# The first block of an attention kernel: Q's and K's shuffles ahead of V's gather, two loads behind all three

## The edit

SyncE issues the first block's V gather and the load of `pk` behind the shuffles of slots 6 and 10 instead of ahead of the slots. GpSimd already waits for V's gather before it loads `wfc`; it now also waits for `wfc` to land (`dWF`) before it loads the third block's x.

```diff
@@ gpsimd_program, load_x
             if b == 2:
+                g.wait_ge(dWF, 16)
                 g.wait_ge(sDN, IDX[("K", 0, 7)] + 1)
@@ sync_program
-        gather_v(0)
-        s.dma_start(pk[:, :], dpk.ap()).then_inc(dPK, 16)
         for t in range(NSLOT):
...
             if t == 6:
                 s.wait_ge(sEV, EVN[IDX[("Q", 0, 7)]])
                 shuffle(Qs, QX, 0)
                 shuffle(Qs, QX, 1)
             if t == 10:
                 s.wait_ge(sEV, EVN[IDX[("K", 0, 7)]])
                 shuffle(Ks, KX, 0, 0, 4)
                 shuffle(Ks, KX, 0, 4, 4)
                 shuffle(Ks, KX, 1)
+                gather_v(0)
+                s.dma_start(pk[:, :], dpk.ap()).then_inc(dPK, 16)
             if 11 <= t <= 14:
                 store_v(t - 7)
```

## The computation

```python
# x: (16, 2048, 1024), 16 heads of 64
Q, K, V = ((x @ W.T).reshape(b, s, 16, 64) for W in (Wq, Wk, Wv))
scores = einsum('bshd,bstd->bsht', Q, K) / 8       # heads against heads, per token
attn = softmax(scores)
x = layernorm(x + einsum('bsht,bstd->bshd', attn, V).reshape(b, s, 1024) @ Wfc.T)
gf = global_net(x.mean(axis=1))
out = x
for _ in range(3):
    c = 0.1 + range * (0.7 * gf + 0.3 * coupling_net(out) - 0.5) * 2   # simplified
    out = out + c * twist(out)
x = layernorm(x + out)
```

## Baseline

| What | us |
|---|---|
| Time, median of 3 runs (1144.73 to 1145.0) | 1144.91 |
| The profiled execution's own time | 1143.47 |
| Span of its slowest core (8 cores: 1134.7 to 1141.6) | 1141.5 |
| TensorE busy in matmuls | 1014.8 (89%) |
| VectorE, ScalarE, GpSimd busy | 696.6, 781.0, 152.6 |
| TensorE's wait ahead of the first scores | 25.2 |
| K's six shuffles: first issue, time over which they were issued | 91.11, 23.54 |
| Issue of `wfc` and of the third block's x by GpSimd | 92.35, 92.86 |

### Its profile

How to read it: one execution, slowest core, us unless ns; L and a number is a source line. 1 busy time by engine, 2 the same in 40 slices (tenths; PEclk the granted TensorE clock), 3 DMA queues, 4 the chain that set the end, 5 groups by cost and what they waited for, 6 DMA issues and landing times.

```text
span 1141.5 us, 22054 instructions; the slowest of 8 cores (1134.7 to 1141.6 us)
## 1 busy us (share of the span) xinstructions
PE 1014.8 (89%) x5936; PEld 507.2 (44%) x5936; DVE 696.6 (61%) x1231; ACT 781.0 (68%) x2066; POOL 152.6 (13%) x337
## 2 busy tenths in 40 slices
PE   1963799999999999999999799999999999999852
PEld 0421355555555555555555443444343434343420
DVE  2210367667677776776777839193929292929395
ACT  0320577887778777887788757576767777777765
POOL 0000000000000000000001110141313140404053
PEclk9996899999999999999999999999999999999977
DMA  8979736659785575856656530114142323231235
GB/s 222 221 168 171 134 91 143 178 146 196 191 168 157 129 177 140 194 143 146 176 138 170 142 75 0 39 57 128 58 114 72 105 82 95 91 109 40 75 112 202
DMA packets 212899, 148.23 MB, mean 130 GB/s; under 512 B 132759, under 2 KB 190359, under 8 KB 211102
## 3 DMA queue, kind: packets, MB, share of 16 engines
q1 hardware_dynamic: 210414, 132.25, 44.2%
q0 software_dynamic: 2368, 14.58, 7.4%
HBM read 94.23 MB, written 50.37 MB: 127 GB/s over the span
## 4 chain that ended last, share of the span: by engine, by line
PE 64%; DVE 11%; issue 8%; DMA 5%; ACT 5%; SPq 5%; DVEq 1%; POOLq 0%; ACTq 0%; POOL 0%
PE D L342 44%; PE S L364 5%; DVE tmp L862 3%; PE S L259 2%; PE AV L287 2%; PE AV L364 2%; PE T L364 2%; SPq L1214 2%; PE T L272 2%; DMA KX<-Ks 2%; DVE Z L879 2%; DMA F<-wv 2%; ACT h L587 2%; PE X L380 1%; PE D L380 1%
## 5 line engine op out<-in xcount | busy, mean ns | idle before, releaser
L512 ACT ACTIVATE Pe<-S,nm 128x128 bf16<-128x128 f32 x512 | 180.9, 366 | 41.2 <-DVE nm L786 36.2
L342 PE MATMUL D<-xT,w 128*128 128x512 bf16 x768 | 184.4, 379 | 0.6
L342 PE MATMUL D<-wv,xT 128*128 128x512 bf16 x512 | 127.5, 399 | 35.0 <-DVE wv L917 28.1
L786 DVE TENSOR_REDUCE nm<-S 128x4 f32<-128x512 f32 x128 | 88.3, 690 | 115.0 <-PE S L259 114.4
L364 PE MATMUL S<-h,w 128*128 128x512 bf16 x384 | 116.1, 384 | 24.4 <-ACT h L587 23.9
L342 PE MATMUL D<-xT,wk 128*128 128x512 bf16 x512 | 121.8, 383 | 3.4 <-DVE wk L917 3.4
L342 PE MATMUL D<-wfc,attT 128*128 128x512 bf16 x512 | 123.1, 385 | 0.0
L342 PE MATMUL D<-xT,wq 128*128 128x512 bf16 x512 | 119.8, 380 | 0.0
L342 PEld LDWEIGHTS D<-xT,w 128*128 128x128 bf16 x768 | 74.2, 98 | 89.9 <-issue 2.9
L512 ACT ACTIVATION_READ_ACCUMULATOR Pe<-S,nm 128x1 f32 x512 | 104.0, 203 | 0.0
L796 DVE TENSOR_TENSOR Pn<-Pe,rl 128x512 bf16<-128x512 bf16 x128 | 88.7, 693 | 23.7 <-DVE rl L792 23.3
(11 more groups left out here) (134 smaller groups left out, 1723.3 us busy)
## 6 DMA issues: line engine op xcount, KB each, us to landing
xr<-xr SPq DMA_DIRECT2D x32, 512.0 KB, 5.7
s_scr<-s SPq DMA_DIRECT2D x32, 512.0 KB, 4.3
sL<-s_scr SPq DMA_DIRECT2D x28, 512.0 KB, 5.1
out<-oT SPq DMA_DIRECT2D x28, 384.0 KB, 4.5
V<-v_scr SPq DMA_DIRECT2D x128, 64.0 KB
QX<-Qs SPq DMA_DIRECT2D x32, 256.0 KB, 4.2
x_scr<-x1T SPq DMA_DIRECT2D x32, 256.0 KB, 3.1
xT<-x_scr SPq DMA_DIRECT2D x32, 256.0 KB, 5.5
```

Of the source, the lines that this page charges most:

```text
L342: mm = te.matmul(out, l, r, start=(k == 0), stop=(k == 7))
L512: ins = a.activation(Pe[u % 2][:, g * 128:(g + 1) * 128], S[u % 2][:, g * 128:(g + 1) * 128], AF.Exp, bias=nm[:, j:j + 1], scale=1.0, accu ...
L786: v.tensor_reduce(nm[:, j:j + 4], S[u % 2][:, :].rearrange("p (g t) -> p g t", g=4), AX.X, ALU.max, negate=True).then_inc(sNM, 1)
```

## Timing with the edit

Change in run time: -1.6%.

The changed kernel takes 1127.23 us (median of 4 runs, 1122.18 to 1129.81) against 1144.95 us: a ratio of 0.9839, 95% interval 0.9801 to 0.9877. The profiled execution took 1129.05 us. One of the four runs of a kernel further down, the one with the output weights alone beside the shuffles, fell into a slow state (1300.96 us, the cores of one die at a granted clock of 0.81 to 0.82) and is left out of its time and ratio.

The account below looks back on a forecast made before the run. It took the first block's stretch as bound by transfers and their order, not TensorE. The second block's Q would start near 114 instead of 133.2 us, a net gain of 15 to 20, likeliest 18: 1127 us, range 1120 to 1134.

Parts of the forecast that it names:

- TensorE's wait of 25.2 us: After the second block's first four V products: TensorE stands still from 93.5 until the first scores at 118.78 us.
- the gather's 13.7 us ahead of the shuffles: First block: V's gather, issued first, holds the queue for 13.7 us from 73.07, with Q's and K's shuffles behind it.
- the sharing with the loads: First block: the shuffles share the DMA engines with the output weights and third block's x, issued at 92.35 and 92.86.
- K's shuffles issued in about 5 us, scores straight after V's products: First block: K's six shuffles issued from about 78.3 to 83.5, landing near 89; scores can start near 94 us.
- The biases as a new wait: First block's softmax: packed biases, issued last, land near 103 us; VectorE waits for them before its first maximum.
- 10 to 11 us from the first maximum to the Q product: From softmax's start near 103 to the second block's first Q product near 114: 10 to 11 us, V products in advance.
- The gather at 0.86 us an issue: SyncE's queue: V's gather at 0.86 us an issue, issued from 83.5 to 97 and landing near 102 us.
- 2 to 3 us lost to early Q shuffles: While K is computed: early Q shuffles (1 MB) may slow the last K weights and x by 2 to 3 us.
- A net gain of 15 to 20 us, likeliest 18: Whole kernel: second block's first Q product near 114 instead of 133.2, kept by later slots; net 15 to 20 us.
- Loads one after the other, no later harm: Output weights run from near 103 to 121, before the first output product near 127; third block's x follows, needed much later.
- The feared 25 us of waiting: Strongest way to the other side: serial, crowded loads delay first output product and later V some 25 us, about 1150; slower 0.04.

## Looking back

### Why the prediction was right

**The cause.** The kernel became faster mainly because the output weights and the third block's x, 6 MB read, no longer run beside K's shuffles. With the old order of issues and only these loads held until the shuffles had landed, the kernel took 0.985 of the time before; with the new order and the loads beside the shuffles, 0.9976; with both, 0.9839. By the median of the eight cores' spans (the median core), which fell by 22.5 us, the loads held back were worth 16.3; the new order added some 6 us once the loads were out of the way, and 3.7 with the loads still beside the shuffles. K's six shuffles took 22.9 us to issue with 6 MB beside them, 17.2 with 4, 11.6 with 2 and 6.6 with none, and the first scores followed. That what is shared is the DMA engines is argued from their busy share, 0.93 to 1.06 while TensorE waited in the kernel before; the runs themselves only move the loads in time. The move on SyncE's queue gained mainly because GpSimd holds the weights until V's gather has landed: with the gather last, the loads came last too.

The Trainium skill, "DMA: Bandwidth & Descriptors", section "Issuing engines are not separate DMA queues", says that transfers issued by SyncE and GpSimd run on the same 16 DMA engines and interleave; the 6.6 to 22.9 us of SyncE's issues, with none to 6 MB of GpSimd's loads beside them, agree. Its section "Queues, rings and completion order" says that an engine takes turns between queue rows packet by packet; no run here shows the turns themselves.

**The forecast of 1127 us, range 1120 to 1134: right, 1127.23.** The prediction gave two reasons for TensorE's wait of 25.2 us, the gather's 13.7 us ahead of the shuffles and the sharing with the loads, and did not say what each was worth. The sharing was most of it: holding the loads alone gave 0.985 by the slowest core and 16.3 of 22.5 us by the median core.

**K's shuffles issued in about 5 us, scores straight after V's products: right.** They took 5.56 us on the slowest core, 7.9 as the median, and on the slowest core the scores followed V's products with no idle time. From VectorE's cast of the last K weights (the last K cast) to the first scores the median fell from 47.2 to 21.9 us.

**The biases as a new wait: right.** They were issued behind the gather, and the first maximum came 7.0 us after the first scores (median; 0.7 before). With the biases issued early it came after 0.5 us and the second block's Q product 5.5 us sooner. That gave 0.9813 of the time before, whose interval overlaps that of the changed kernel, and nothing on the median core (1118.6 against 1118.0): on the slowest core VectorE's first residual sum then waited 10.0 us for a store of V that stood behind other loads, and TensorE 6.3 us for VectorE.

**10 to 11 us from the first maximum to the Q product: 11.4 measured** (median).

**The gather at 0.86 us an issue: too slow.** That price was read where the gather ran beside the second block's x. In the changed kernel, where that x had landed, its 16 issues took 9.18 us on the slowest core, 0.57 each, so the biases landed sooner than forecast.

**2 to 3 us lost to early Q shuffles: not seen.** The last two K casts were 6.1 us apart before and after (medians), and in the changed kernel Q's shuffles were issued from just behind the first of the two on. On its slowest core the two were 8.0 us apart, and on two cores of the kernel before 7.7.

**A net gain of 15 to 20 us, likeliest 18: the mechanism was right; that the size came out so near was in part luck.** The stage from the last K cast to the second block's first Q product became 21.8 us shorter (median), more than forecast, since the gather was faster and no time was lost to Q's early shuffles. The time is that of the slowest core, though, and the forecast took one core for all. In the profiled execution of the changed kernel that core had its last K cast at 77.57 us, while the slowest core before had it at 71.54. Its sum is 77.57 + 40.02 + 1009.5 = 1127.1 us, against 71.54 + 61.44 + 1008.6 = 1141.6: 21.4 us won in the stage, 6.0 lost to later weights, 0.9 elsewhere. That is 14.5 us between these two executions; between the medians of the runs it is 17.7, and the median core gained 22.5. That the change itself made the weights late is not shown: over the eight kernels profiled here the latest last K cast of an execution came at 72.4 to 79.2 us, and at 79.2 in the one that only holds the loads back and issues Q's shuffles late. Why the late core was not also the slowest before, when another core had its last K cast at 75.24, is not settled; there the stage was shorter for that core (58.4 us against a median of 61.7), and no run isolates this.

**Loads one after the other, no later harm: right.** The output weights were issued at 105.93 and had landed by 122.59, when the third block's x was issued; the first output product started at 130.96. The feared 25 us of waiting, by the first output product and later by V, did not come. Without the wait of x for the weights the kernel took 1126.39 us, a ratio of 0.9829, so that added wait makes no measured difference beside the new order.

### What to carry to other kernels

When a transfer on the critical path is slow, first see what else moves at that time and by when it is wanted: 6 MB that were needed some 30 us later or more cost this kernel about 1.5%, and holding them back gave it back without any new order on the queue that waited. After such a move read again what stood last in the moved group; here 12 KB of biases, harmless before, became the gate of the softmax, and taking that wait away exposed a store of V behind it and left the time where it was, within the intervals. Take the slowest core's inputs into the sum, not those of the one core whose rows are at hand.

### What the runs showed that was not expected

- The delay is close to a straight line in the bytes beside the shuffles: 6.6, 11.6, 17.2 and 22.9 us for K's six issues with 0, 2, 4 and 6 MB read, about 2.7 us per MB.
- SyncE pays for contention in its issue time, not only in landing: six issues of K held its queue for 23.54 us before, and in the kernel with the biases issued early two loads of residual rows held it for 16.61 us with the output weights beside them, with a store of V that VectorE needed standing behind. In the kernel before, where both large loads had landed by then, these two took 1.40 us; in the changed kernel they take 12.02.
